# A tap shared by ScalarE and GpSimd, both halves of du on GpSimd, the products of the history behind the first rows

**Profile.** How to read it: one execution, slowest core, us unless ns; L and a number is a source line. 1 busy time by engine, 2 the same in 40 slices (tenths; PEclk the granted TensorE clock), 3 DMA queues, 4 the chain that set the end, 5 groups by cost and what they waited for, 6 DMA issues and landing times.

```text
span 66.8 us, 1678 instructions; the slowest of 8 cores (66.4 to 66.8 us)
## 1 busy us (share of the span) xinstructions
PE 62.0 (93%) x579; PEld 54.0 (81%) x579; DVE 51.6 (77%) x109; ACT 50.7 (76%) x116; POOL 54.5 (82%) x66
## 2 busy tenths in 40 slices
PE   4999989989999999999997999999999999999920
PEld 1367658947899999999996999999899999999800
DVE  4116999999999999999999588989688788646320
ACT  3456659979899999999989989799559995932200
POOL 3029994699599989989999999999999999999000
PEclk9999999999999999999999999999999999999999
DMA  0799998999999999999995000000000000000002
GB/s 0 210 75 246 306 328 298 324 309 295 353 327 338 322 335 352 335 329 295 335 346 196 21 0 0 0 10 0 0 0 0 0 10 0 0 0 0 10 0 79
DMA packets 2584, 10.65 MB, mean 160 GB/s; under 512 B 520, under 2 KB 1032, under 8 KB 2320
## 3 DMA queue, kind: packets, MB, share of 16 engines
q1 hardware_dynamic: 2432, 10.52, 50.7%
q10 hardware_dynamic: 144, 0.02, 0.3%
HBM read 10.41 MB, written 0.13 MB: 158 GB/s over the span
## 4 chain that ended last, share of the span: by engine, by line
PE 70%; DVE 16%; issue 8%; ACT 1%; DVEq 0%; POOL 0%; POOLq 0%
PE ps L1230 13%; PE ps L1260 10%; PE ps L974 7%; PE ps L1235 7%; PE ps L1174 6%; PE ps L1070 4%; DVE X L826 4%; PE ps L1085 4%; PE ps L1026 3%; DVE X L808 2%; DVE ch L710 2%; DVE ch L714 2%; PE ps L1250 2%; DVE X L818 2%; PE ps L1003 2%
## 5 line engine op out<-in xcount | busy, mean ns | idle before, releaser
L350 POOL TENSOR_TENSOR diagA<-ident,Aneg 128x256 f32<-128x256 f32 x14 | 8.2, 612 | 3.6 <-DVE Aneg L702 3.6
L535 ACT ACTIVATE dA<-dt,Aneg 128x127 f32<-128x127 f32 x28 | 9.0, 396 | 0.0
L390 POOL TENSOR_TENSOR ET<-ET,duT 128x512 f32<-128x512 f32 x6 | 7.6, 1273 | 0.7 <-ACT ET L528 0.7
L808 DVE TENSOR_TENSOR_SCAN X<-dA,ps 128x512 f32<-128x512 f32 x6 | 7.3, 1220 | 0.3 <-PE ps L1085 0.2
L974 PE MATMUL ps<-zeros 128*128 128x512 bf16 x17 | 6.6, 498 | 0.9 <-POOL zeros L329 0.9
L407 POOL TENSOR_TENSOR early<-wgu,early 128x384 f16<-128x384 f32 x8 | 7.3, 916 | 0.0
L1085 PEld LDWEIGHTS ps<-Bh,ET 128*128 128x128 f32 x56 | 6.9, 192 | 0.3
L1085 PE MATMUL ps<-Bh,ET 128*128 128x1 f32 x56 | 6.8, 242 | 0.0
L412 POOL TENSOR_TENSOR dA<-wd,dA 128x768 f16<-128x768 f32 x4 | 6.7, 1662 | 0.0
L399 POOL TENSOR_TENSOR ET<-wgu,ET 128x768 f16<-128x768 f32 x4 | 6.5, 1666 | 0.0
L1070 PE MATMUL ps<-diagA,tail 128*128 128x256 f32 x24 | 6.5, 393 | 0.0
(11 more groups left out here) (178 smaller groups left out, 173.7 us busy)
## 6 DMA issues: line engine op xcount, KB each, us to landing
wgu<-w_gu SPq DMA_DIRECT2D x8, 768.0 KB, 18.2
wd<-w_dn SPq DMA_DIRECT2D x2, 1536.0 KB, 20.0
pk<-first SPq DMA_DIRECT2D x1, 257.5 KB, 3.1
xzs<-xz SPq DMA_DIRECT2D x1, 256.0 KB, 5.2
pk<-later SPq DMA_DIRECT2D x1, 193.0 KB, 5.5
xrs<-xr SPq DMA_DIRECT2D x1, 128.0 KB, 15.2
out<-softplus SPq DMA_DIRECT2D x1, 128.0 KB, 2.0
ident<-eye SPq DMA_DIRECT2D x1, 64.0 KB, 3.0
```

Of the source, the lines that this page charges most:

```text
L350: nc.gpsimd.tensor_tensor(diagA[:, h, i:i + PAIR, :], ident[:, :].unsqueeze(1).to_broadcast([P, PAIR, P]), Aneg[:, h * NS + PAIR * s:h * N ...
L390: nc.gpsimd.tensor_tensor(ET[:, s - 1, :, :, :], ET[:, s - 1, :, :, :], duT[:, :].rearrange("p (h d) -> p h d", h=H).unsqueeze(2).to_broad ...
L535: ins = nc.scalar.activation(own, dt[:, h, T + 1:], ACT.Exp, scale=Aneg[:, h * NS + n:h * NS + n + 1])
L808: nc.vector.tensor_tensor_scan(X[:, n, :, :].rearrange("p k h t -> p (k h t)"), dA[:, n, :, :].rearrange("p k h t -> p (k h t)"), drives(s ...
```

**Old kernel.**

| | before |
|---|---|
| time, median of 3 runs | 68.5 us (68.44 to 68.53) |
| profiled execution's own time | 68.54 us |
| its span (slowest core; all cores 66.4 to 66.8) | 66.8 us |
| busy: TensorE / VectorE / ScalarE / GpSimd | 62.0 / 51.6 / 50.7 / 54.5 us |
| granted TensorE clock, all cores | 0.997 to 1.0 |
| share of the chain that ended last: TensorE / VectorE / issue | 70% / 16% / 8% |

**Task.**

```
xc = conv4(in_proj(ctx)) + conv_b         # 4 taps along time, per channel
u  = silu(xc)
dt_low, B, C = x_proj(u)
dt = softplus(dt_proj(dt_low) + dt_proj_b)
A  = -exp(A_log)
state = state * exp(dt * A) + (dt * u) * B   # over time, 16 states per channel
y  = sum_n(state * C) + D * u;  y = y * silu(layernorm(x))
x  = x + tanh(g_xattn) * y
...                                        # routing (top 8 of 32) and the experts
```

**Patch.**

- ScalarE, besides the first tap of half 1, writes the product of the second tap to a new tile `second`; GpSimd adds it to `ch`, between its third and fourth diagonal. VectorE makes taps 2 and 3 of half 1 instead of 1, 2 and 3.
- GpSimd multiplies both halves of `du`; VectorE no longer makes the second one. GpSimd builds eight diagonals ahead of 1 + e (ten before), two behind it and ahead of du (one before), and two ahead of the first product with `duT` (one before).
- TensorE's products for `pBh` move from ahead of the products for `pbc` and the rows of B to behind them, into another bank; ScalarE's copy of them moves behind its first two exponentials `dA0`.
- In `transposed` (called for dt and for du) the matmul of zeros after the first transpose goes.

```diff
--- before.py
+++ after.py
@@ -85,6 +85,7 @@
         diagD = sb("diagD", [P, H, P])
 
         ch = sb("ch", [P, H, L])
+        second = sb("second", [P, L])
         u = sb("u", [P, H, L])
         st1 = sb("st1", [P, H, 6])
         mv1 = sb("mv1", [P, H, 2])
@@ -189,7 +190,7 @@
 
         pWc = ps[:, 2, :]
         pbc = ps[0:PARTS, 3, 0:T]
-        pBh = ps[:, 3, T:T + NS]
+        pBh = ps[:, 6, T:T + NS]
 
         def pv(h):
             return ps[:, 4 + h, 0:L]
@@ -255,6 +256,7 @@
 
         proj_ready, taps0_done, taps1_done, u_ready = (
             sem("proj_ready"), sem("taps0_done"), sem("taps1_done"), sem("u_ready"))
+        second_made = sem("second_made")
         z_stats, z_mean, z_minus, z_log, z_rstd, z_shift = (
             sem("z_stats"), sem("z_mean"), sem("z_minus"), sem("z_log"), sem("z_rstd"), sem("z_shift"))
         zn_ready, ez_done, ez_log, z_sigmoid, sz_ready = (
@@ -339,11 +341,12 @@
                 pool.wait_ge(ev_done, h + 1)
                 nc.gpsimd.tensor_scalar(wv[:, h, :], ev[:, h, 0:L], 1.0, 1.0, ALU.add, ALU.mult).then_inc(wv_done, 1)
 
-            def times_u():
-
-                pool.wait_ge(dt_ready, 1)
-                pool.wait_ge(u_ready, 1)
-                nc.gpsimd.tensor_tensor(du[:, 0, :], dt[:, 0, :], u[:, 0, :], ALU.mult).then_inc(du0_ready, 1)
+            def times_u(h):
+
+                pool.wait_ge(dt_ready, h + 1)
+                pool.wait_ge(u_ready, h + 1)
+                nc.gpsimd.tensor_tensor(du[:, h, :], dt[:, h, :], u[:, h, :], ALU.mult).then_inc(
+                    (du0_ready, du1_ready)[h], 1)
 
             def diagonal(s, h):
                 i = PAIR * (s - 1)
@@ -356,14 +359,25 @@
                 for h in range(H):
                     diagonal(s, h)
 
+            def add_second():
+
+                pool.wait_ge(taps1_done, 1)
+                pool.wait_ge(second_made, 1)
+                nc.gpsimd.tensor_tensor(ch[:, 1, :], ch[:, 1, :], second[:, :], ALU.add).then_inc(taps1_done, 1)
+
             pool.wait_ge(ident_in, 16)
             pool.wait_ge(A_ready, 1)
-            for s in range(1, 6):
-                diagonals(s)
+            diagonals(1)
+            diagonal(2, 0)
+            add_second()
+            diagonal(2, 1)
+            diagonals(3)
+            diagonals(4)
             one_plus(0)
             one_plus(1)
-            diagonal(6, 0)
-            times_u()
+            diagonals(5)
+            times_u(0)
+            times_u(1)
 
             pool.wait_ge(bc_kept, 1)
             pool.wait_ge(bc_high, 1)
@@ -415,7 +429,7 @@
             pool.wait_ge(later_in, 16)
             nc.gpsimd.tensor_tensor(diagD[:, :, :], ident[:, :].unsqueeze(1).to_broadcast([P, H, P]),
                                     c2("D").unsqueeze(2).to_broadcast([P, H, P]), ALU.mult).then_inc(diagD_ready, 1)
-            diagonal(6, 1)
+            diagonals(6)
             pool.wait_ge(duT_kept, 1)
             leave_first()
             diagonal(7, 0)
@@ -457,6 +471,7 @@
             act.wait_ge(proj_ready, 2)
             nc.scalar.activation(ch[:, 1, :], proj(1)[:, 0:L], ACT.Identity, scale=tap(1, 0),
                                  bias=tap(1, TAPS)).then_inc(taps1_done, 1)
+            nc.scalar.activation(second[:, :], proj(1)[:, 1:1 + L], ACT.Copy, scale=tap(1, 1)).then_inc(second_made, 1)
             act.wait_ge(Wc_ready, 1)
             nc.scalar.activation(WcT[:, :, :].rearrange("p k d -> p (k d)"), pWc, ACT.Copy).then_inc(Wc_kept, 1)
             act.wait_ge(taps0_done, TAPS)
@@ -490,8 +505,6 @@
             nc.scalar.activation(bcf[:, :], pbc, ACT.Copy).then_inc(bc_kept, 1)
             nc.scalar.activation(bc[:, :], pbc, ACT.Copy).then_inc(bc_high, 1)
 
-            act.wait_ge(Bh_ready, 1)
-            nc.scalar.activation(Bh[:, :], pBh, ACT.Copy, scale=c0("flag")).then_inc(Bh_kept, 1)
 
             def full_decay(h, k):
 
@@ -509,6 +522,8 @@
 
             full_decay(0, 0)
             full_decay(0, 1)
+            act.wait_ge(Bh_ready, 1)
+            nc.scalar.activation(Bh[:, :], pBh, ACT.Copy, scale=c0("flag")).then_inc(Bh_kept, 1)
             act.wait_ge(dtT_psum, 1)
             nc.scalar.activation(dtT[:, :], pdtT, ACT.Copy).then_inc(dtT_kept, 1)
             cut(0)
@@ -709,7 +724,7 @@
                 dve.wait_ge(taps0_done, k)
                 nc.vector.scalar_tensor_tensor(ch[:, 0, :], proj(0)[:, k:k + L], tap(0, k), ch[:, 0, :], ALU.mult,
                                                ALU.add).then_inc(taps0_done, 1)
-            for k in range(1, TAPS):
+            for k in range(2, TAPS):
                 dve.wait_ge(taps1_done, k)
                 nc.vector.scalar_tensor_tensor(ch[:, 1, :], proj(1)[:, k:k + L], tap(1, k), ch[:, 1, :], ALU.mult,
                                                ALU.add).then_inc(taps1_done, 1)
@@ -757,9 +772,6 @@
             less(1)
             add_log(0)
             add_log(1)
-            dve.wait_ge(dt_ready, H)
-            dve.wait_ge(u_ready, H)
-            nc.vector.tensor_tensor(du[:, 1, :], dt[:, 1, :], u[:, 1, :], ALU.mult).then_inc(du1_ready, 1)
 
             def full_drive(h):
 
@@ -1015,9 +1027,6 @@
 
             pe.wait_ge(later_in, 16)
             for h in range(H):
-                ins = mm(pBh, u[:, h, 0:T], c2("xw_bc", h * PARTS, NS), start=(h == 0), stop=(h == H - 1))
-            ins.then_inc(Bh_ready, 1)
-            for h in range(H):
                 ins = mm(pbc, c2("xw_bc", h * PARTS, PARTS), u[:, h, T:L], start=(h == 0), stop=(h == H - 1))
             ins.then_inc(bc_ready, 1)
 
@@ -1026,18 +1035,19 @@
                     ins = mm(brow0[:, n, :], c2("xw_bc", k * PARTS + n, 1).to_broadcast([P, P]), u[:, k, :],
                              start=(k == 0), stop=(k == H - 1))
             ins.then_inc(b0_ready, 1)
+            pe.wait_ge(gsum_kept, 1)
+            for h in range(H):
+                ins = mm(pBh, u[:, h, 0:T], c2("xw_bc", h * PARTS, NS), start=(h == 0), stop=(h == H - 1))
+            ins.then_inc(Bh_ready, 1)
 
             def transposed(bank, tile, ready, came):
 
                 for h, (signal, n) in enumerate(came):
                     pe.wait_ge(signal, n)
                     ins = nc.tensor.transpose(bank[:, h * P:(h + 1) * P], tile[:, h, 0:T], ident[:, :])
-                    if h == 0:
-                        keep_awake(7, FILL_DT)
                 ins.then_inc(ready, 1)
 
             pe.wait_ge(ident_in, 16)
-            pe.wait_ge(gsum_kept, 1)
             transposed(pdtT, dt, dtT_psum, ((dt_ready, 1), (dt_ready, 2)))
 
             def rows(s):
```

**Outcome.** The edit hardly moved the run time (+0.43%).

The changed kernel takes 68.85 us (median of 7 runs, 68.69 to 69.0) against 68.53 us of the kernel before in the same comparison: a ratio of 1.0043, with a 95% interval of 1.0029 to 1.0056. That is 0.3 us slower.

A forecast was written before the change was run, and what follows sets the result against it. The prediction took chains between engines as the bound, with VectorE turning in 2.4 us per step from the first loop scan. 68.5 plus 0.2 for that scan's lateness gave 68.7, taken as 68.65, range 68.3 to 68.9.

The forecast's parts named there:

- The shared tap gains about nothing: Taps of half 1: GpSimd's sum waits for ScalarE's product, so VectorE ends at about 8.95 instead of 9.0.
- TensorE's saved time is hidden behind GpSimd: Before the first loop scan: two fills (0.21 each) dropped, 0.35 of history products moved; the scan waits for neither.
- GpSimd's queue is late by about 0.55 us: Between 1 + e and first product with duT: 1.85 us extra work against 1.22 slack; product starts near 18.05.
- The scan comes 0.2 us later: First loop scan: state products' second half waits for GpSimd, ends near 19.9; scan starts 0.2 after 19.75.
- VectorE sets the pace of the loop, and the first scan's start moves the end one to one: From the first loop scan: VectorE turns in 2.4 us per step, hardly waiting; that scan's start shifts the end equally.
- The strongest way to the other side: u of half 1 up to 0.4 us earlier, GpSimd's stretch too; scan gains 0.3, time 68.2; faster given 0.22.

The follow-up runs named there:

- TensorE's part alone: Kernel before plus only the change's TensorE and ScalarE part: pBh products behind the rows, their copy behind two exponentials, two fills gone; 68.34 us, ratio 0.9958.

**Why the prediction was right, and which of its steps were mis-sized or wrong.**

The main cause is that GpSimd was given both the second half of `du` (0.7 us) and two more diagonal products (0.57 us each) between 1 + e and the first product with `duT`, where it had 0.50 and 0.72 us of idle. That pushed the first loop scan from the 6.92 us after `dt` that the rest of the change allows to 7.42. Either load alone fits: with the second du back on VectorE the scan came at 6.93 and the kernel took 68.51 us, and with the second du on GpSimd, the tap on VectorE and the diagonals in their old order it came at 6.92 and the kernel took 68.25 us. With both loads and the tap on VectorE it came at 7.43 and the kernel took 68.83 us. These last two kernels differ only in that two more diagonals stand behind 1 + e, and by 0.74% of the time (their ratios to the kernel before are 0.997 and 1.0044).

The forecast was 0.15 us slower at 68.65 with a range of 68.3 to 68.9; measured were 68.85, near the upper end, and 0.32 us slower, twice as much. The direction and the mechanism (GpSimd's queue makes the first loop scan late) were right, and that the scan's lateness came out near its forecast is in part luck, as two errors met in it.

The sum, in medians of eight cores from the first tap to the output: TensorE's shorter path (history products behind the rows of B, no fill between the transposes, ScalarE's copy later) gives 0.24 back (7.16 to 6.92 with that part alone); GpSimd's lateness takes 0.50 (6.92 to 7.42); the shared tap takes 0.09 (7.12 to 7.21); the first two steps of the loop take 0.05, and the stretch behind the sixth scan gives 0.06. Together +0.34, as the whole stretch shows (58.38 to 58.72). The 0.09 of the tap is not seen in the time: with the tap back on VectorE the ratio was 1.0044, and 1.0043 with it shared.

- **The shared tap gains about nothing.** Right in its reason: the sum on GpSimd waits for ScalarE, and VectorE waits 0.52 us for the sum on core 3. The size hangs on the core: the stretch from the first tap to `dt` was 6.84 us on core 0 and 7.27 on core 7 against 7.12 before. The forecast had one time for ScalarE's first tap. In the trace of after it starts 0.42 us behind VectorE's first on core 0 (5.89 against 5.47), 0.78 on core 3 (6.54 against 5.76), where it waited for the second projection, and 0.85 on core 4 (5.78 against 4.93), where it stood right behind ScalarE's table load (4.48 to 5.76). The later it is, the longer is the detour.
- **TensorE's saved time is hidden behind GpSimd.** Right for the whole change, and shown by its reverse: with TensorE's part alone the kernel took 68.34 us, ratio 0.9958. The forecast did not price this part by itself. The scan had waited for TensorE only 0.16 us before, and it gained 0.24, since VectorE's own work ahead of it moved up as well. TensorE's transposes of dt came without the fill between them, so ScalarE, which had waited 0.43 us for them, went on sooner: its last input of the two scans over 256 steps was there 3.73 us after `dt` instead of 3.96 (core 3), the two scans took 2.32 us instead of 2.48, and VectorE's first drive of the loop started 4.92 us after `dt` (17.51 against 12.59) instead of 5.13.
- **GpSimd's queue is late by about 0.55 us.** The mechanism was right, the size too large: relative to `dt`, the first product with `duT` started 0.32 us later than before (4.90 to 5.22). The forecast's own terms, 1.85 us of work against 1.22 of idle, leave 0.63 and not 0.55. The first extra diagonal found all its room in the 0.50 us of idle (the product for du starts 0.55 us after `dt` in both kernels); the rest was 0.68 for du and 0.57 for the other diagonal, against 0.72 of idle. What was mis-sized is an unstated term, that all other work on GpSimd costs what it did. The first subtraction that splits B and C took 0.43 us instead of 0.61, since VectorE no longer multiplied beside it: 0.68 + 0.57 - 0.72 - 0.18 = 0.35, about what was measured. Against the kernel with TensorE's part alone, where ScalarE's exponentials came 0.24 us earlier (4.66), the product was 0.56 late, and that is the lateness that costs the 0.50.
- **The scan comes 0.2 us later.** Measured 0.26 relative to `dt`. Two errors met here: the product with `duT` was less late than forecast, but more time lies behind it. The forecast had 0.5 us from the end of that product to the scan (19.45 to 19.95), with about 0.4 for the second half of the state products; on core 3 it was 0.79: the product ended at 19.60, that half took 19.65 to 20.26, and the scan started at 20.39.
- **VectorE sets the pace of the loop, and the first scan's start moves the end one to one.** The first half is wrong, though it did not change the sum; the second held within 0.01 us (the stretches behind the first scan gave +0.05 and -0.06). TensorE's queue has 0.81 + 0.22 + 0.92 + 0.44 = 2.39 us per step without a wait, and that is the pace of the scans; VectorE alone turns in 2.31 us, as it did in the kernel with the second du back on it, behind a third scan that had come late. So a late start of the state products moves TensorE's whole queue, and nothing behind it makes that up.
- **The strongest way to the other side** was that u of half 1 comes up to 0.4 us earlier and GpSimd's stretch with it. On core 0 the way from the first tap to `dt` did shorten by 0.31 us (7.15 to 6.84), and the scan came 7.42 us after `dt` there too: GpSimd's stretch from `dt` on is as long on every core, and the time is that of the slowest core.

The Trainium skill ("Trainium Architecture — The Big Picture", "The five engines, in one table") lists streaming elementwise work among what GpSimd is not for, as twice as slow as VectorE. This trace agrees: a product of 128x512 f32 takes 1.27 us on GpSimd and 0.67 on VectorE (there with one operand in PSUM). So what fits is decided by GpSimd's time for the work, not VectorE's, and here one half of du together with two diagonals was more than the idle time held.

**What to carry to other kernels.**

Before work is moved to an engine "with slack", add up that engine's queue between two fixed points, one that starts it and one that something waits for, and compare with the idle rows between just these two; a total busy share (82% here) says nothing of that. Two moves that each fit can overflow together: the second du fitted alone, two displaced diagonals fitted alone, both cost 0.5 us and turned a gain of 0.3% into a loss of 0.4%. Work put off in an in-order queue falls due later: with the diagonals of steps 6 and 7 moved behind the first product, three of them fell into turns of the loop that had only 0.2 us to spare, and cost 1.15 us there.

**What the runs showed of the hardware.**

**A product on VectorE slows a GpSimd operation beside it.** The timelines of core 5, with TensorE's part alone (GpSimd, then VectorE, du split between them):

```profile
12.97 0.73 POOL L346 TENSOR_TENSOR du<-dt,u 128x256 f32<-128x256 f32 x1 [0.52 <-DVE dt L750]
13.65 0.61 POOL L370 TENSOR_TENSOR bcr<-bcf,bc 96x128 f32<-96x128 f32 x1
...
13.32 0.66 DVE L761 TENSOR_TENSOR du<-dt,u 128x256 f32<-128x256 f32 x1
```

and core 5 with both halves of du on GpSimd and the diagonals as before:

```profile
13.22 1.41 POOL L348 TENSOR_TENSOR du<-dt,u 128x256 f32<-128x256 f32 x2 [0.52 <-DVE dt L764]
14.59 0.42 POOL L383 TENSOR_TENSOR bcr<-bcf,bc 96x128 f32<-96x128 f32 x1
```

The same subtraction takes 0.61 us while VectorE's product runs into it and 0.42 when it does not; it was 0.60 or 0.61 on every core in the three kernels with a du on VectorE and 0.42 to 0.44 on every core in the four without. The Trainium skill ("SBUF — State Buffer", "SBUF: two separate sides") says that an operation of VectorE with two inputs in SBUF and one of GpSimd that reads SBUF take a shared port pair in turn, each for its whole length. The rows fit this: VectorE's product starts at 13.32 inside GpSimd's, which ends at 13.70, and ends at 13.98; the subtraction whose row starts at 13.65 ends at 14.26, 0.28 after that. The length shows the wait; no idle time stands ahead of the row.

**The named releaser can be the wrong one.** On core 3 after, the first state products' weight load waited 0.54 us, by the profile for a drive of VectorE. The drive it needed had run from 17.88 to 18.55, while GpSimd's first half of the product with `duT` ended at 18.92, just ahead of the load at 19.03.

**Left open.** The third scan's extra 0.5 us (5.38 instead of 4.91 from the first scan) with the second du on VectorE, seen on all eight cores, was not traced to a cause; it bears on that kernel alone, not on the measured change.
